# Loads of gate weights moved behind the first read of the sorted rows, in an attention and expert kernel

## The diff under test

The wait for the expert numbers and the first four gate loads leave their place ahead of the wait for the sends. They are now issued behind the read of group 0 and ahead of the reads of groups 1 to 5.

```diff
-            sp.wait_ge(S["ids_done"], 1)
 
             def tile_weights(j):
 
                 e = sp.value_load(ids_u[0:1, j:j + 1], min_val=0, max_val=E - 2)
                 sp.dma_start(w_gate_t[:, j % AHEAD, :, :],
                              halves_d[1:E, :, :, 1, :][bass.ds(e, 1)].rearrange("a p l n -> p (a l) n")
                              ).then_inc(S[f"wt{j % AHEAD}"], 16)
 
-            for j in range(AHEAD):
-                tile_weights(j)
             sp.wait_ge(S["sent"], 16 * NT)
             for g in range((SORTED + 3) // 4):
                 t0, t1 = 4 * g, min(4 * g + 4, SORTED)
                 sp.dma_start(xrows[:, t0:t1, :], xs_d[t0 * P:t1 * P, :].rearrange("(t p) c -> p t c", p=P)
                              ).then_inc(S[f"sg{g}"], 16)
+                if g == 0:
+                    sp.wait_ge(S["ids_done"], 1)
+                    for j in range(AHEAD):
+                        tile_weights(j)
             for j in range(AHEAD, SORTED):
                 sp.wait_ge(S["gu_mm"], 16 + j - AHEAD + 1)
                 tile_weights(j)
```

## What the kernel has to compute

```python
logits = x @ w_router
probs = softmax(logits)
topk_vals, topk_idx = top_k(probs, 2)
up = einsum('btd,edh->ebth', x, w_up)
gate = silu(einsum('btd,edh->ebth', x, w_gate))
exp_out = einsum('ebth,ehd->ebtd', up * gate, w_down)
for i in range(1):
    sel = (topk_idx[..., i][None] == arange(7)[:, None, None])
    out = out + 2.0 * topk_vals[..., i:i + 1] * einsum('ebt,ebtd->btd', sel, exp_out)
shared = x @ ws_up * silu(x @ ws_gate) @ ws_down
return out + shared
```

## Where the time went without the edit

| what | before |
|---|---|
| median of three runs | 927.8 us (927.46 to 928.78) |
| the profiled execution | 927.84 us, its span 926.1 us |
| TensorE busy over the span | 840.9 us (91%) |
| VectorE, ScalarE, GpSimd busy | 750.8, 733.2, 599.8 us |
| granted TensorE clock, mean | 0.979 |
| gate loads, sorted tiles | 4 from 835.33 us, 18 from 862.86 us |
| reads of the sorted rows | 6 from 856.05 us |

### Its profile

How to read it: one execution, slowest core, us unless ns; L and a number is a source line. 1 busy time by engine, 2 the same in 40 slices (tenths; PEclk the granted TensorE clock), 3 DMA queues, 4 the chain that set the end, 5 groups by cost and what they waited for, 6 DMA issues and landing times.

```text
span 926.1 us, 20819 instructions
## 1 busy us (share of the span) xinstructions
PE 840.9 (91%) x6552; PEld 593.2 (64%) x6552; DVE 750.8 (81%) x1866; ACT 733.2 (79%) x1999; POOL 599.8 (65%) x931
## 2 busy tenths in 40 slices
PE   4469989999999999999999999999999999999893
PEld 4356656666666666666666666666666666575793
DVE  7959877887798778877987798778877877687894
ACT  7348888888888988888888888888888887865572
POOL 4257768776877677767776777677656666127492
PEclk9779999999999999999999999999999999999997
DMA  9100001000100010000010000000000000323553
GB/s 213 36 2 20 25 19 31 26 24 13 35 27 26 13 30 27 25 19 24 25 27 23 25 26 24 25 25 19 2 2 2 2 3 2 126 69 92 148 167 111
DMA packets 54283, 36.72 MB, mean 40 GB/s; under 512 B 8384, under 2 KB 53056, under 8 KB 54176
## 3 DMA queue, kind: packets, MB, share of 16 engines
q1 hardware_dynamic: 52960, 32.88, 12.9%
q0 software_dynamic: 1216, 2.51, 0.8%
HBM read 22.23 MB, written 12.36 MB: 37 GB/s over the span
## 4 chain that ended last, share of the span: by engine, by line
PE 57%; DVE 24%; ACT 8%; issue 6%; POOL 3%; DMA 1%; SPq 0%; DVEq 0%; ACTq 0%; POOLq 0%
PE psum L1444 20%; PE psum L1469 8%; PE psum L1313 8%; PE psum L1458 6%; DVE pcs L1031 5%; DVE accs L1060 4%; ACT probs L708 4%; PE psum L1429 3%; PE psum L1449 3%; DVE psum L1049 3%; POOL R L479 2%; PE psum L1494 2%; DVE negmax L1042 2%; PE psum L1431 2%; PE psum L1446 1%
## 5 line engine op out<-in xcount | busy, mean ns | idle before, releaser
L1444 PE MATMUL psum<-QK 128*128 128x128 f32 (+3 forms) x1024 | 374.6, 451 | 0.8 <-ACT probs L708 0.5
L708 ACT ACTIVATE probs<-psum,negmax 128x128 f32<-128x128 f32 (+3 forms) x512 | 266.7, 529 | 60.7 <-DVE negmax L1049 46.2
L479 POOL TENSOR_TENSOR R<-pcs 128x512 f32<-128x512 f32 x128 | 175.1, 1389 | 58.3 <-DVE pcs L1031 58.3
L1049 DVE CUSTOM_DVE_ANT_0 psum<-psum,causal 128x384 f32<-128x384 f32 (+1 forms) x256 | 156.9, 638 | 61.7 <-PE psum L1449 61.2
L1444 PEld LDWEIGHTS psum<-QK 128*128 128x128 f32 x1024 | 163.7, 192 | 49.0 <-issue 41.7
L1060 DVE SCALAR_TENSOR_TENSOR accs<-probs,coef,accs 128x128 f32<-128x128 f32 (+3 forms) x256 | 168.8, 659 | 3.3 <-ACT accs L717 3.3
L505 POOL TENSOR_TENSOR coef<-rden,wslot 128x2 f32<-128x2 f32 x256 | 53.0, 207 | 173.7 <-DVE rden L1055 173.7
L1031 DVE TENSOR_TENSOR pcs<-psum,arena 128x512 f32<-128x512 f32 x256 | 162.1, 675 | 3.8 <-POOL R L479 2.7
L717 ACT ACTIVATE accs<-probs,coef 128x128 f32<-128x128 f32 (+3 forms) x256 | 148.2, 579 | 17.2 <-POOL coef L505 17.1
L1458 PE MATMUL psum<-ident,accs 128*128 128x128 f32 x640 | 115.2, 279 | 17.7 <-ACT QK L685 10.8
L685 ACT ACTIVATE QK<-psum 128x384 f32<-128x384 f32 x235 | 116.2, 494 | 7.8 <-PE psum L1431 7.7
(11 more groups left out here) (259 smaller groups left out, 1442.1 us busy)
## 6 DMA issues: line engine op xcount, KB each, us to landing
weight_halves<-whl SPq DMA_DIRECT2D x48, 128.0 KB, 2.2
arena<-weight_halves SPq DMA_DIRECT2D x22, 256.0 KB, 3.1
arena<-weight_halves SPq DMA_DIRECT2D x7, 512.0 KB, 6.8
wst<-in_L_ffn_w_up_dram SPq DMA_DIRECT2D x14, 128.0 KB, 2.4
wst<-in_L_ffn_w_gate_dram SPq DMA_DIRECT2D x14, 128.0 KB, 2.4
wst<-in_L_ffn_w_down_dram SPq DMA_DIRECT2D x14, 128.0 KB, 2.5
sorted_rows<-arena SPq DMA_DIRECT2D x1, 1430.0 KB, 11.4
QK<-sorted_rows SPq DMA_DIRECT2D x5, 260.0 KB, 4.0
```

Of the source, the lines that this page charges most:

```text
L479: pool.tensor_tensor(R[u][:, :, :, 0:3:2, half * HALF:(half + 1) * HALF].rearrange("p t e j f -> p (t e) j f"), halves(pc, half), halves(p ...
L708: act.activation((expB if e else expA)[:, k % (4 if e else 3), 0:w], area, ACT.Exp, scale=1.0 if k % TB < 2 else -1.0, bias=negmax[k % 4][ ...
L1049: dve.tensor_tensor_reduce(score_area(k, e), score_area(k, e), causal[:, T - w:T], -1.0, 3e38, ALU.add, ALU.min, accum_out=negmax[k % 4][: ...
L1444: pe.matmul(o, QK[:, u, e, rows], QK[:, u, 2, 0:w], start=True, stop=False)
```

## Expected

The prediction took TensorE to bound the stretch between the shared expert and the sorted tiles. Its sum was 927.8 us plus 5.1 us for the late first expert product = 932.9 us, range 930.6 to 934.9 us.

## Measured

Slower: a run takes 0.69% more time than it did.

The changed kernel took 934.44 us (median of 8 runs, 933.58 to 935.95) against 928.13 us before (8 runs, 927.46 to 928.78): ratio 1.0069 with a 95% interval of 1.0058 to 1.0080, that is 6.3 us slower. The execution that the profile shows took 935.91 us, 1.5 us over that median; its span is 934.2 us against 926.1 us.

The account below looks back on a forecast made before the run.

Parts of the forecast that it names:

- The sends gain nothing from the loads' leaving: Sixteen sends on GpSimd, 833.9 to 853.6 us, one each 1.31 us: the gate loads beside them cost nothing visible.
- TensorE bounds this stretch: Last tenth of the kernel, between shared expert and sorted tiles: TensorE bounds it, so what is lost there reaches the end.
- Four turns of fetch and issue, 1.47 us each, delay the second read by 5.9 us: On the queue between the reads of groups 0 and 1: second read moves from 856.6 to about 862.5 us.
- The turn is 0.56 us of issue, the rest the fetch: Gate loads on the queue: of the 1.47 us pitch 0.56 us is issue, the rest fetching the expert number.
- 3.35 us from issue to use: Second read: used 3.35 us after its issue before, so there at 865.9 us after the change, 5.9 us late.
- The first product is 5.1 us late: First expert product on TensorE: starts after 0.5 us of transposes, at 866.4 instead of 861.26 us.
- Little is given back, and the clock only widens the range: Behind the first product: vector work keeps its fixed order, little is regained; a lower TensorE clock widens the range upwards.
- The strongest way to the other side: Sends at 0.96 us end about 5 us earlier, loads issue at 0.56 us: 927.2 us; within 0.2% 0.05, faster 0.02.

## Review

### Why the prediction was right, and one term too small

The prediction was 932.9 us, between 930.6 and 934.9 us, slower with a chance of 0.93. Measured was 934.44 us, 6.3 us slower where 5.1 us were expected.

- The main cause of the measured outcome, 6.3 us more: the read of the second group of sorted rows stands in one queue behind four fetches of expert numbers and four gate loads, and TensorE's program needs that group transposed before its first expert product. It waited 6.30 us for it where it had waited 0.16 us, and its first expert product came 5.73 us later. With the same loads put behind all six reads of sorted rows, that wait was gone (and another one, for the first gate load, made that kernel 4.4 us slower than before). With four bare fetches in that place and no added transfer the kernel was 2.0 us slower.
- "The sends gain nothing from the loads' leaving": right. From first to last start they took 19.7 us in both kernels. So nothing stood against the loss.
- "TensorE bounds this stretch": not in all of it. Of the 16 us from 856 to 872 us it was busy for 11.09 us in the kernel before, and the chain that ended last ran there for the most part through VectorE and ScalarE. What the forecast took from it held: with the clock at full, the way from the first expert product to the unbroken row of products was 10.42 us whether the read was late or not, so nothing of the delay was made up.
- "Four turns of fetch and issue, 1.47 us each, delay the second read by 5.9 us": right. It began 6.45 us behind the first instead of about 0.5 us, 5.9 us more.
- "The turn is 0.56 us of issue, the rest the fetch": only in part. Four bare fetches put between the first two reads cost about 0.54 us each, and with the fetches done earlier the loads came every 0.73 to 0.86 us, about 0.56 us of it the issue. The sum of the turn was still the measured 1.47 us, so nothing of the forecast hung on it.
- "3.35 us from issue to use": 3.6 us. A small miss. With four bare fetches and no load ahead of the read it was 3.0 us, so in the changed kernel the loads ahead of the read held it up by about 0.6 us. With the fetches done earlier and the loads closer together, the second read was issued 2.6 us earlier but took 4.9 us, and the kernel was no faster than the changed one beyond the intervals (934.22 us).
- "The first product is 5.1 us late": 5.73 us. The transposes ahead of it took 0.90 us of TensorE's time instead of about 0.5 us, since they ran at half clock, and the read was used 0.25 us later after its issue than taken.
- "Little is given back, and the clock only widens the range": the first half was right, and the clock is the term that was mis-sized, set at nothing in the sum. The granted clock fell to 0.50, and the work from the first product to the unbroken row took 12.41 us instead of 10.42 us, 1.99 us more in the profiled execution. With TensorE kept busy by 26 unused products through the wait for the second group, this stretch was 10.42 us again, although the read was as late. The Trainium skill, TensorE: Matmul & The Clock Gate, section "Wait — 56ns, not 53.3ns?", gives 106.7 ns from start to start of 128-column products on a cold array and 55.6 ns on a warm one. The trace agrees: the chain of waits gives 24 of them 2.56 us here (107 ns each), and at full clock 24 of them take 1.34 us from their first start to that of the next group (56 ns each; 872.35 to 873.69 us in the kernel before).
- The medians are only 6.3 us apart, or 7.0 us in the second set of runs of the changed kernel, against 7.7 us in the trace at the unbroken row. The profiled execution was itself 1.5 us longer than its median, but it had lost 1.45 us already near 817 us, ahead of the change, where twelve products took 4.44 us instead of 2.75 us at a fallen clock. The 7.7 us are counted from the first read and do not hold that loss, so it does not explain why the medians are closer. The split into 5.7 us for the read and 2.0 us for the clock is therefore shown for the profiled execution alone; in the medians the busy TensorE bought no difference clear of the intervals (934.08 against 934.44 us), and how often and how long the clock falls there was not measured. That the forecast came within 1.5 us of the median is so in part luck: it left out both the clock's loss and what made the medians differ by less than the traces.
- The strongest way to the other side, sends that speed up and loads that issue at 0.56 us each, failed at both ends: the sends kept their pace, and the loads took 1.47 us a turn as before. Where they were made to issue faster, the second read landed later. Its own terms add up to a read there at about 857 us and not 858 us, which changes nothing, as TensorE was busy until about 859.9 us.

### What to carry to other kernels

A read that is needed at once should not stand behind prefetches on its queue: count the queue's own work (fetches of register values as well as issues) between two transfers and ask for each which instruction waits for it: here four loads delayed by 5.9 us a read for which TensorE stood waiting. A stretch in which the queue merely waits for a semaphore is the place to try first for such loads: here, beside the sends, they did not slow the sends (19.7 us with them and without). Moving them behind the last read instead still cost 4.4 us, because then the first load came too late. To the idle time of TensorE add what the clock can take behind it; it is read from the granted clock and from the length of equal instructions on either side.

### What the runs showed of the hardware that was not expected

- The granted clock can fall during a wait of little more than 1 us. TensorE has two waits of about 1.5 and 1.1 us there, with 0.84 us of products between them, ahead of the transposes of the first group. In four traces (the expert numbers fetched early, TensorE kept busy, four bare fetches added, the changed kernel again) the clock fell to 0.50 during the second of them (with bare fetches it was 0.78 from 857.0 to 857.5 us and 0.50 in the next half microsecond); in three (the kernel before, the first trace of the changed kernel, the loads behind all six reads) the same waits left it at 1.00. So equal code saw either clock. TensorE's timeline of the kernel with bare fetches shows it, 12 equal products taking 0.84 us and then 1.46 us:

```profile
855.93 0.84 PE L1316 MATMUL psum<-R,probs 128*128 128x128 f16 x12 [1.54 <-DVE probs L1133]
857.92 1.46 PE L1316 MATMUL psum<-R,probs 128*128 128x128 f16 x12 [1.15 <-DVE probs L1133]
```

- The clock fell at a place without a new wait too, near 817 us in the first trace of the changed kernel (0.73 over 5 us, where the other six traces have 1.00). That alone made the execution 1.45 us longer. A difference between two single traces is therefore better counted from a mark close ahead of the change.
- Fast issue bought less than it seemed to: four loads of 256 KB issued within 2.9 us instead of 5.0 us raised the landing of the 260 KB read behind them from 3.5 us to 4.85 us, half of the 2.6 us by which the read was issued earlier.
